# Convolution values as fp32 column strips from a second, tap-shifted copy of ctx

### What is the reference?

```python
H = 8; D = 16                      # C = 128 channels, L = 256 positions
def _gconv(x, w):                  # x [B, C, L], w [C, C//H, 3]
    xp = jnp.pad(x, ((0,0),(0,0),(1,1)), mode='reflect')
    return conv_general_dilated(xp, w, (1,), 'VALID', feature_group_count=H)
v = k = ctx
qh, kh, vh = (_gconv(a, w).reshape(B, H, D, L) for a, w in ((q, wq), (k, wk), (v, wv)))
scores = einsum('bhdl,bhdm->bhlm', qh, kh) / sqrt(8) - 1e9 * mask
att = softmax(scores); o = einsum('bhlm,bhdm->blhd', att, vh).reshape(B, L, C)
y = layernorm(o + swapaxes(q, 1, 2)) * gamma + beta; x = swapaxes(y, 1, 2)
# then: mha1(x, x), layer norm; mha2(x, ctx), layer norm; ffn, layer norm
```

### What does the change do?

The host lays out a second copy of ctx, `ctx_cols`: for each unit, 96 rows (3 taps x 2 groups x 16 channels) by 4 pairs of groups by 512 positions, fp32. It is loaded into `c_cols`, one buffer, in a new queue step `load_columns`. The first value step of a convolution unit is now four fp32 matmuls of 512 columns, one for each pair of groups: the 96x32 weights are stationary, and the outputs go to four strips of 32 partitions of one bank. ScalarE copies the bank to `v_cols`, the second value step turns it with four 128x128 transposes, and ScalarE evicts all four tiles at once. Value slots of the middle units move from 0 and 1 to 1 and 2, and the strip matmuls come ahead of the scores of their slot. The release of `c_pad` and `x_parts` hangs on the k projection, no longer on the values. Many pairs of waits trade places, and a bank's wait comes behind the data's in the turns. The scratch for dynamic DMA is given a size.

```diff
-        work=[((0,), 'values', 1, 0),
-              ((1,), 'values', 1, 1),
+        work=[((1,), 'values', 1, 0),
+              ((2,), 'values', 1, 1),
...
-        queue=['fill1_0', 'load_c', 'fill1_1', 'load_x', 'store', ...
+        queue=['fill1_0', 'load_c', 'fill1_1', 'load_x', 'load_columns', 'store', ...
...
         start_queue=['fill1_0', 'fill1_1', 'load_c', 'store', 'load_x', 'load_next', 'store_turned',
-                     'load_constants', 'fill0_0', 'load_x_ffn', 'load_resid', 'fill0_1'],
+                     'load_constants', 'fill0_0', 'load_x_ffn', 'load_columns', 'load_resid', 'fill0_1'],
...
+            def load_columns(u):
+                if u.u:
+                    sp.wait_ge(work_mm, banks.count(units[u.u - 1], "values", 0))
+                sp.dma_start(c_cols[0:ROWS, :, :], io["ctx_cols"][u.u]).then_inc(cols_in, 16)
...
+            def value_columns(u, bank, piece, pieces):
+                cols = slice(TOK * piece // pieces, TOK * (piece + 1) // pieces)
+                for pair in range(PAIRS):
+                    mm = nc.tensor.matmul(bank[32 * pair:32 * (pair + 1), cols], c["conv"]["v"][:, pair, :],
+                                          c_cols[0:ROWS, pair, cols], start=True, stop=True,
+                                          tile_position=(0, 32 * pair))
+                return mm
...
             def value_step(u, i, bank, piece, pieces):
...
+                if p.conv and i == 0:
+                    if piece == 0:
+                        pe.wait_ge(cols_in, 16 * (u.u + 1))
...
+                    mm = value_columns(u, bank, piece, pieces)
+                elif p.conv:
+                    if piece == 0:
+                        pe.wait_ge(work_out, banks.count(u, "values", 0))
+                    for j in range(TILES * piece // pieces, TILES * (piece + 1) // pieces):
+                        mm = nc.tensor.transpose(bank[:, j * P:(j + 1) * P], v_cols[:, j * P:(j + 1) * P], c["ident"][:, :])
...
-                    if p.conv:
-                        for tap in range(3):
-                            at = j * P + tap
-                            mm = nc.tensor.matmul(bank[:, j * P:(j + 1) * P], c_pad[:, u.par, i, at:at + P],
-                                                  c["conv"]["v"][:, tap, :], start=(tap == 0), stop=(tap == 2))
...
             def value_out(u, i, bank):
                 H = u.phase.H
-                if i == 0 and u.u >= 2:
+                if u.phase.conv and i == 0:
+                    nc.scalar.activation(v_cols[:, :], bank[:, :], ACT.Copy).then_inc(work_out, 1)
+                    return
+                if (u.phase.conv or i == 0) and u.u >= 2:
                     act.wait_ge(att_pv, TILES * (u.u - 1))
...
+def _shifted(a):
+    L = a.shape[2]
+    padded = a[:, :, [1, *range(L), L - 2]]
+    taps = np.stack([padded[:, :, tap:tap + L] for tap in range(3)])
+    return taps.reshape(3, -1, 2, 4, 32, L).transpose(1, 0, 4, 3, 2, 5).reshape(-1, 96, 4, 2 * L)
```

### Where does the old version spend its time?

How to read it: one execution, slowest core, us unless ns; L and a number is a source line. 1 busy time by engine, 2 the same in 40 slices (tenths; PEclk the granted TensorE clock), 3 DMA queues, 4 the chain that set the end, 5 groups by cost and what they waited for, 6 DMA issues and landing times.

```text
span 585.9 us, 16787 instructions; the slowest of 8 cores (581.1 to 585.9 us)
## 1 busy us (share of the span) xinstructions
PE 534.8 (91%) x5994; PEld 438.0 (75%) x5994; DVE 456.9 (78%) x1762; ACT 403.5 (69%) x808; POOL 357.1 (61%) x574
## 2 busy tenths in 40 slices
PE   7879999899999899898999989888999889999996
PEld 6767777677777777676777768677878767889896
DVE  6669888798989878889898898756777867665766
ACT  4237686777777787777887967867776789644530
POOL 3325688968677786877688868767584445331212
PEclk9989999999999999999999999999999999999999
DMA  5553554744344357776858486677947861043022
GB/s 145 146 110 86 131 139 122 196 133 120 99 111 124 96 146 184 167 179 187 204 165 185 140 212 115 175 181 222 199 130 163 225 210 59 6 141 109 2 71 73
DMA packets 140011, 82.17 MB, mean 140 GB/s; under 512 B 10088, under 2 KB 139672, under 8 KB 139928
## 3 DMA queue, kind: packets, MB, share of 16 engines
q1 hardware_dynamic: 137688, 79.91, 52.7%
q10 hardware_dynamic: 2240, 1.19, 0.9%
HBM read 27.69 MB, written 14.69 MB: 72 GB/s over the span
## 4 chain that ended last, share of the span: by engine, by line
PE 55%; DVE 16%; POOL 10%; ACT 7%; issue 6%; DMA 4%; SPq 1%; ACTq 0%; DVEq 0%; POOLq 0%
PE bank L1271 7%; PE bank L1254 7%; PE bank L1197 6%; DVE junk L1600 6%; PE bank L1142 6%; PE bank L1179 5%; PE bank L1099 4%; PE bank L1116 4%; PE bank L1096 4%; DVE bank L1612 3%; PE bank L1122 3%; POOL parts L1794 2%; POOL yproj L1790 2%; ACT probs L1385 2%; PE bank L1238 2%
## 5 line engine op out<-in xcount | busy, mean ns | idle before, releaser
L1385 ACT ACTIVATE probs<-bank 128x512 f32<-128x512 f32 x256 | 152.2, 600 | 57.7 <-DVE bank L1612 44.4
L1600 DVE CUSTOM_DVE_ANT_0 junk<-bank,mask 128x256 bf16<-128x256 f32 (+1 forms) x512 | 153.3, 350 | 16.2 <-PE bank L1142 15.3
L1826 POOL TENSOR_TENSOR rstd<-moments,minus_half 128x1 f32<-128x1 f32 x80 | 47.1, 589 | 90.5 <-DVE moments L1696 86.8
L1612 DVE TENSOR_TENSOR bank<-bank,mask0t 128x512 f32<-128x512 f32 x96 | 66.1, 695 | 15.3 <-PE bank L1179 14.9
L1197 PE MATMUL bank<-probs,vals 128*17 128x128 f32 x2048 | 68.4, 274 | 1.5 <-ACT probs L1385 1.5
L1790 POOL TENSOR_TENSOR yproj<-yproj,parts 128x512 f32<-128x512 f32 x46 | 53.4, 1161 | 22.2 <-ACT parts L1346 21.8
L1794 POOL TENSOR_TENSOR parts<-yproj,parts 128x512 bf16<-128x512 f32 x46 | 53.5, 1165 | 12.9 <-ACT parts L1446 10.5
L1197 PEld LDWEIGHTS bank<-probs,vals 128*17 128x17 f32 x2048 | 50.6, 97 | 8.5 <-issue 2.3
L1142 PE MATMUL bank<-k_stack,q_stack 96*128 96x128 bf16 (+1 forms) x512 | 46.9, 220 | 9.9 <-DVE max_parts L1600 5.5
L1179 PE MATMUL bank<-q_stack 99*128 99x128 bf16 x512 | 50.5, 221 | 2.1 <-DMA q_stack<-max_rows 1.9
L1591 DVE TENSOR_REDUCE max_parts<-bank 128x4 f32<-128x512 f32 x64 | 42.1, 684 | 11.0 <-PE bank L1142 10.6
(11 more groups left out here) (182 smaller groups left out, 1448.4 us busy)
## 6 DMA issues: line engine op xcount, KB each, us to landing
q_stack<-parts SPq DMA_DIRECT2D x134, 128.0 KB
k_stack<-parts SPq DMA_DIRECT2D x96, 128.0 KB
q_stack<-parts SPq DMA_DIRECT2D x96, 64.0 KB
rows_o<-resid SPq DMA_DIRECT2D x8, 512.0 KB, 3.4
cols_o<-y_t SPq DMA_DIRECT2D x16, 256.0 KB, 3.1
xin<-cols_o SPq DMA_DIRECT2D x16, 256.0 KB, 4.5
resid<-rows_o SPq DMA_DIRECT2D x8, 512.0 KB, 4.7
x_pad<-in_x SPq DMA_DIRECT2D x8, 256.0 KB, 3.7
```

The costliest lines, as they stand in the source:

```text
L1385: nc.scalar.activation(probs[:, i % RING, :], tbank[i % 2][:, :], ACT.Exp).then_inc(att_exp, 1)
L1600: ins = nc.vector.tensor_tensor_reduce(out=junk[:, i % 2, cols], in0=sbank[i % 2][:, cols], in1=mask, scale=1.0, scalar=LOWEST, op0=ALU.ad ...
L1612: nc.vector.tensor_tensor(bank, bank, mask.unsqueeze(1).to_broadcast([P, 4, P]), ALU.add).then_inc(att_masked, 1)
L1826: nc.gpsimd.tensor_tensor(r, var, c["minus_half"][:, :], ALU.pow).then_inc(rstd_done, 1)
```

### How long did it take before?

| what | value |
|---|---|
| time, median of 3 (lowest, highest) | 588.99 us (586.82, 589.06) |
| profiled execution: span of the slowest core | 585.9 us |
| spans of the 8 cores | 581.1 to 585.9 us |
| PE busy | 534.8 us (91%) |
| DVE busy | 456.9 us (78%) |
| ACT busy | 403.5 us (69%) |
| POOL busy | 357.1 us (61%) |
| chain that ended last | PE 55%, DVE 16%, POOL 10%, ACT 7%, issue 6%, DMA 4% |
| mean granted TensorE clock of the core | 0.995 |

### Did it help?

Slower: a run takes 1.9% more time than it did.

The changed kernel takes 600.69 us (median of 6 runs, 597.36 to 610.61) where the kernel before takes 588.81 us: the ratio is 1.0191, with a 95% interval from 1.016 to 1.0221. It is slower by about 12 us. In the run of 610.61 us the cores of one die had a lower granted clock (0.904 to 0.950); the medians of this text take such runs in, and the ratios leave them out.

What follows compares the result with a forecast made beforehand. The prediction took TensorE to set the convolution stage's pace, with VectorE the next limit. From 588.99 us it took off 7 us for cheaper values and added 2 us at the start: 584.0 us, range 578.5 to 590 us.

Steps and rivals of the forecast that it cites:

- The cost of the start: Ahead of unit 1's k projection: TensorE stands 2 to 4 us for unit 0's columns, less 1.5 us saved, about 2 us.
- the landing time of a 512 KB transfer: In the start's estimate: a 512 KB transfer takes 4.7 us to land; the new 768 KB load is issued behind the first fills.
- The strips: In each convolution unit's values: four strip matmuls of 512 columns run beside each other in 1.0 us; four transposes add 0.44 us.
- 70% of TensorE's saving: Convolution units 1 to 7: of 1.45 us given back per unit, 70% reaches the end, about 7 us.
- the pace of the stage: Convolution stage: TensorE sets the pace, its chain of waits running through the value matmuls, about 2.9 us a unit.
- The strongest way to a slower kernel: Convolution values: strips do not overlap, 4.4 us a unit instead of 2.9, near 600 us; slower by over 0.5%: chance 0.11.

### Why was the prediction wrong?

**The main cause is the place of the first load of the columns in the start's queue.** It stands behind the fills of unit 0, is issued at 16.87 us and lands 8.4 us later (core 4), and TensorE, which goes through its list in order, stands for 8.47 us ahead of the value step; nothing behind it can run. On the eight cores it stands 6.0 to 8.6 us. With that one step moved ahead of the fills and nothing else changed, the kernel takes 590.62 us instead of 600.69 us, and the first exponential comes at 39.0 us instead of 49.7 us. With the loads put into the old kernel and no strip at all, it takes 611.17 us. What is left of the loss at the start is the later loads: with the first one early and the later ones left out, so that all units use unit 0's columns, the first exponential comes at 35.99 us, 0.3 us behind the kernel before, and the kernel takes 585.44 us.

**The cost of the start was seen and mis-sized.** The forecast had the values of unit 0 waiting for a 768 KB load behind the fills, with TensorE standing 2 to 4 us, for about 2 us net. The start cost 14.1 us (first exponential at 49.72 us, 35.66 us before, medians of the cores). From the q projection of unit 1 to the first scores core 4 needs 11.1 us more, nearly all in three terms: the standing, 8.47 us; the k projection at the lower clock, 3.91 us in place of 2.21; and the value step with its eviction between strips and transposes, 3.47 us in place of 2.70. From there to the first attended scores come 1.7 us more on core 4, as the transfer of the maxima, issued 0.24 us behind the second load of columns, takes longer (a wait of 4.25 us, 1.86 us before). Core 4 was the slowest core up to there before the change, so its own loss is 12.2 us; the medians of that wait, 3.88 us after and 0.10 us before, account for more of the 14.1 us. The forecast took the landing time of a 512 KB transfer, 4.7 us, from rows of later stages, and never worked out when the load could be issued. At the start, where fills and columns shared the DMA engines (DMA share 0.92 from 20 to 25 us), 768 KB took 8.4 us.

**The clock was left out of the sum.** The granted clock of core 4 was 1.00 before the wait, 0.50 from 20 to 30 us, that is 1.2 GHz in place of 2.4, and back at 1.00 from 33 us. With 120 filler matmuls in the wait the first exponential came 2.65 us earlier, and 3.9 us earlier on the four cores whose clock they held at 1.00 up to the first scores. Behind the wait for the maxima it fell again, on core 4 from 46.5 to 56 us, and on every core 4.1 to 6.8 us of unit 0's attention ran at 0.50; in the kernel before that happened on core 4 alone. Unit 0's attention took 1.6 us longer (25.44 us from its first exponential to unit 1's, 23.86 us before), and 23.91 us with the first load early and the later ones left out, where the clock fell there on one core only. The Trainium skill, TensorE: Matmul & The Clock Gate, under What's actually happening, says that the array's default state is the throttled one and that activity releases it; these rows agree.

**The strips were priced right.** The forecast was that four fp32 strips of 512 columns run beside each other in 1.0 us and that the transposes hold TensorE 0.44 us. In a middle unit they hold it 0.97 and 0.47 us, where the old values held it 2.8 us (two halves of 1.39 us, by the forecast 2.9 us). The old matmuls took 12 records of 128 columns in 1.39 us; by an estimate at that pace, without overlap, the 8 records of 512 columns would take 1.39 / 12 x 4 x 8 = 3.7 us. The Trainium skill, TensorE: Matmul & The Clock Gate, under Why this matters for your kernels, has small matmuls whose outputs lie in distinct column groups run together, with 2.38 times the speed for three of 512 columns; the trace agrees that they overlap, 3.7 us against 0.97 us for four.

**That 70% of TensorE's saving would come back was wrong: in the convolution stage next to nothing did.** The forecast took TensorE for the pace of the stage, since the chain ran through the value matmuls. From the first exponential to that of unit 8 it is 207.44 us before and 206.90 us after: 1.6 us lost in unit 0, as above, and 1.3 us won from unit 1 on (182.79 and 181.47 us; the three are medians of their own). TensorE's rows of core 4 say where the saving went. Windows of 175 us within the stage, before and then after (us, busy us and instructions of PE, PEld, DVE, ACT, POOL, then PEclk, DMA share, GB/s), with groups of matmuls in each (instructions | busy us, mean ns | idle us before them and their releaser): L1179 and L1221 make the attended scores, L1154 is the transposes of the new values:

```profile
50.00:225.00 175.00, 164.45 (x2020) 126.24 (x2018) 148.83 (x633) 131.60 (x280) 134.42 (x266) 1.00 0.47 127
...
L1179 PE MATMUL bank<-q_stack 99*128 99x128 bf16 x434 | 42.7, 220 | 0.1
```
```profile
62.00:237.00 175.00, 157.78 (x1957) 114.16 (x1955) 150.06 (x644) 134.82 (x284) 135.31 (x268) 1.00 0.57 150
...
L1221 PE MATMUL bank<-q_stack 99*128 99x128 bf16 x436 | 42.6, 220 | 6.8 <-ACT probs L1440 6.7
L1154 PE MATMUL bank<-ident,v_cols 128*128 128x128 f32 x24 | 3.8, 279 | 2.9 <-ACT v_cols L1411 2.9
```

TensorE is busy 6.7 us less and idle 6.7 us more. The matmuls that make the attended scores stand 6.7 us more, until ScalarE's exponentials free their bank, and the transposes stand 2.9 us until ScalarE has copied the strips, a wait that the change itself brings in; other groups stand less. The exponentials in turn wait for VectorE's mask additions, and did so before:

```profile
ACT probs L1385 <- DVE bank L1612: 22.0, 33, 2.1
```
```profile
ACT probs L1440 <- DVE bank L1669: 19.2, 29, 2.1
```

These rows (us in all, times, longest) are of the waits of core 4 before, 50 to 225 us, and after, 60 to 235 us. So a second chain, through VectorE and ScalarE, lay close behind TensorE's. With two of the three taps left out of the old kernel, which takes 10.7 us of TensorE's time out of this stage and adds no transfer, copy or step, only 3.5 us came back, a third, and the kernel took 584.83 us. The changed kernel takes out 8.1 us (19.54 us before, 11.45 us after, medians of the cores); a third of that would be 2.7 us.

**In the stage the transfers cost time in unit 0 and not behind it.** With the first load early, leaving out the later ones moves the first exponential from 39.03 to 35.99 us and brings unit 1's 1.4 us closer behind it. From unit 1 to unit 8 it is 183.00 us with them and 182.25 us without, and 181.47 us in the changed kernel with all of them. What parts these three shows in the clock: in all of them, and with two taps left out too, it falls to 0.50 for some 3.4 us at a time in the middle of the stage, on one core of eight in the changed kernel's profile and on five in both with the early load; in the kernel before it does so on none. Cores without such a fall take 180.9 to 181.8 us in the changed kernel, 181.3 to 182.5 us with the early load and 180.9 to 181.8 us without the later ones; cores with one or more take 184.6 us, 182.9 to 186.6 us and 182.2 to 183.3 us. Nothing of this was in the forecast. These falls come in all kernels in which the values take less of TensorE and in none that keeps all the old matmuls, but that the lighter work is their cause no run was made to show. A chain that runs through an engine does not say how close behind it the next chain lies.

**The strongest way to a slower kernel was named wrongly.** It was that the strips might not overlap, for a time near 600 us. That the time came out there is luck: it came by the start, and the strips overlapped.

**Left open.** Behind the convolution's attention the kernels with the strips are quicker, 248.5 to 249.0 us where those with the old values need 250.6 to 251.1 us. The swapped waits alone do not bring it (250.72 us), nor do the later loads (249.01 us without them); no run tells what does.

### What carries over to other kernels?

Price a new transfer from the moment when its queue can issue it, behind everything in that queue that waits, and hold that against the moment when an in-order engine first needs it. At the start of a kernel there is no earlier work to hide it, and one move of a load ahead of waiting fills was worth 10 us here. Where two engines are busy for 94% and 85% of a stage, do not count on most of what the busier one saves: here a third came back. Test it first by leaving the work out, and look at the granted clock of every core when an engine has been given less to do.

### What was not expected of the hardware?

- A transfer of 768 KB issued behind the fills took 8.4 us to land on core 4 (7.2 to 8.6 us over the cores), against 4.7 to 4.8 us for one of 512 KB in later stages. Issued at 3.77 us among the first loads of the kernel it took 11.2 us, but no engine waited for it.
- Fillers of 6.87 us kept the clock at 1.00 while TensorE waited, but on three of eight cores it fell to 0.50 within 4 us behind them, on core 4 with gaps of only 1.50 and 0.81 us in TensorE's timeline around the strips.
- With two of three taps left out, the clock fell to 0.50 in the middle of a busy stage on four of eight cores, on core 6 behind gaps of 0.51 and 0.82 us.
- Extra traffic lengthened a small transfer on the path: TensorE's wait for the turned maxima of 12 KB was 0.10 us before (median of the cores), 4.48 us with the early load, and 0.55 us with the later loads left out.
